# Eight products of zeros left out at the start of a four-layer transformer kernel

## The chip, the cores and the metric

The kernel runs on the 8 NeuronCores of one Trainium2 chip. All cores run one program, each on 2 of the 16 sequences, and no core talks to another. The metric is the device time of the slowest core, in microseconds (us). TensorE is called PE, its weight loads PEld, VectorE DVE, ScalarE ACT, GpSimd POOL, SyncE SP.

## The reference

The input is 16 sequences of 256 tokens of width 128, in float32. Four branches follow each other, each as

```
x = x + layernorm(branch(layernorm(x)))
```

1. softmax attention with 16 heads of width 64: `qkv = x @ w_qkv`, `softmax(q k^T * SCALE) @ v`, then `@ w_out + b_out`
2. a feed-forward layer with a shared expert and 8 routed ones (two per token), hidden width 256, SiLU gates
3. a linear attention with 16 heads of width 8, decayed by cumulated gates, as cumulative sums over positions
4. a feed-forward layer with 16 routed experts (two per token, chosen in groups) of inner width 64, with a shared one

The change lies ahead of the first branch's projections.

## The kernel before, in words

A core holds two streams (`n` = 0, 1), each a sequence of 256 tokens in two tiles of 128. Every stage has a helper on each engine, and at the end of each engine's block the helpers are called in an order written out by hand, one long list for each engine. Engines are in step through semaphores alone; each engine runs its list strictly in that order. Where a factor needs float32 accuracy it is split into a rounded part and a rest (`_hi`, `_lo`), and `product` (L170 to L182; its products are L175 and L180) adds three products, hi by hi and the two mixed ones.

What happens at the start, in the order in which it is needed:

- SP's list starts with the DMA of x of stream 0, then the parts of `w_qkv` (L441 to L450), x of stream 1, `w_out`, the small weights and the constants. ACT's list starts with two DMAs of its own, the identity and one key part (L1142, L1143).
- POOL clears `gate_a`, a tile of 128 x 256 that the routing of the second branch needs (`clear_gate_a`, L1348), and signals `gate_zeroed`. Then it makes `1/std` of stream 0 (L1359).
- DVE takes mean and variance of x (L1534, L1539), and with POOL's `1/std` makes y, the normed x (L1553).
- PE's list starts with `warm(0)` to `warm(7)`. Each waits for `gate_zeroed` and multiplies the cleared tile with itself in float32 (L507); nobody reads the result. The trace shows each as two MATMULs and two LDWEIGHTS, 16 of each in all. Its bank of PSUM is the one that `transpose_y(0, 0)` uses next, in PE's own order.
- Then PE transposes y (`transpose_y`, L516). ACT and DVE make `yT_hi` (L1000) and `yT_lo` (L1559) of it, and PE goes on with `project_qk(0)` (queries and keys of the first head pair), two `project_v`, `project_qk(1)`, `scores(0)` (L541) and so on. Their weights are split by ACT (`wv_hi` and others, L1115) and DVE as they land. DVE takes the rows' maxima of the scores (`neg_max`, L1641), ACT the exponentials (L1027).

In PE's block `take` waits until the bank's last reader is done, and `weights_ready` for a part of the weights.

Of the kernel before, what the change touches and what calls it, by code (L numbers as in the profile page):

```python
# [198 lines left out]
def build(nc, a, out):  # L199
    with ExitStack() as ctx:  # L200
# [270 lines left out]
        def _(pe):  # L471
            held, waited = {}, {}

            def take(what, *key, until):


                b = home(what, *key)
                for release in held.get(b, ()):
                    pe.wait_ge(*release)
                held[b] = until  # L480
                return bank[b]
# [22 lines left out]
            def warm(i):  # L504
                pe.wait_ge(gate_zeroed, 1)
                b = take("warm", until=[])
                pe.matmul(b[:, 0:N], gate_a[:, 0, :], gate_a[:, :, :].rearrange("p t d -> p (t d)"), start=True, stop=True)  # L507

            def transpose_y(stage, n):
                k = Y_NO[stage, n]  # L510
                if k == 0:
                    pe.wait_ge(const_loaded, 16)
                pe.wait_ge(y_ready, k + 1)
                b = take("y", stage, n, until=[(yT_lo_ready, k + 1)])
                for t in range(TT):
                    ins = pe.transpose(tile(b, t), y[:, n, t, :], ident)  # L516
                ins.then_inc(y_transposed, 1)
# [207 lines left out]
                    ins = pe.matmul(tile(b, t), tile(lin_oT[n], t), small[:, SMALL["woT"]], start=True, stop=True)  # L725
                ins.then_inc(lin_out_done, 1)

            warm(0)
            warm(1)
            warm(2)  # L730
            warm(3)
            warm(4)
            warm(5)
            warm(6)
            warm(7)
            transpose_y(0, 0)
            project_qk(0)
            project_v(0, 0)
# [1734 lines left out]
```

## Time and profile before

| | us |
|---|---|
| median of 3 runs | 203.69 (203.51 to 204.73) |
| profiled execution | 187.01 |
| span of its slowest core (core 6) | 185.1 |
| spans of all cores | 184.1 to 185.1 |
| PE busy in that span | 167.7 (91%) |
| DVE busy | 161.8 (87%) |
| ACT busy | 123.5 (67%) |
| POOL busy | 100.7 (54%) |

The profiled execution is a single one; its time beyond the span, 1.9 us, lies around the first and the last instruction of the slowest core. The busy time of PE is an overlap of pipelined instructions: a MATMUL of 0.28 us is followed by the next after 0.12 us. So the distance between two starts is the pace, and the busy share is no measure of what PE could still do. The column PEclk is the clock that the throttle's records show, as a share of 2.4 GHz.

### The profile page before, as it was taken

The page shows a single profiled execution, that of the slowest core. Times are in us where ns is not written, and L with a number is a line of the kernel's source. Part 1 is how long each engine was busy: PE and PEld are TensorE (multiplying, and loading weights), DVE is VectorE, ACT ScalarE, POOL GpSimd, SP SyncE. Part 2 cuts the span into 40 slices and gives each one's busy share as a digit, 9 for nine tenths or more (in the row PEclk, how much of TensorE's full clock was granted, in tenths as well). Part 3 has the DMA queues.
Part 4 walks back from the last instruction along what each step waited for, and adds up shares of the span by engine and source line. Part 5 has one row for each costly group of instructions (what it writes and reads, how often), then busy time and mean ns, then how long its engine had stood idle before and what let it go on. Part 6 is the DMA issues. An engine that isn't in the chain of part 4 may idle for free. (4 is left out here: it accounts for less than half of the span.)

```text
span 185.1 us, 4032 instructions; the slowest of 8 cores (184.1 to 185.1 us)
## 1 busy us (share of the span) xinstructions
PE 167.7 (91%) x1286; PEld 140.2 (76%) x1286; DVE 161.8 (87%) x498; ACT 123.5 (67%) x319; POOL 100.7 (54%) x134
## 2 busy tenths in 40 slices
PE   7779999999999999999999999997787996889880
PEld 6457787778798788888899999995362495878760
DVE  1379989997989999999999999998898879789995
ACT  3077999997999999984743545670140488998630
POOL 1107976865398687959454007404526626645741
PEclk9999999999999999999999999999997899999996
DMA  4796810003740004400000000000000000000001
GB/s 94 135 300 223 260 55 2 4 2 95 263 127 30 4 0 131 129 0 4 0 0 2 4 2 0 4 0 0 0 0 2 4 0 0 4 0 0 4 0 57
DMA packets 4164, 8.96 MB, mean 48 GB/s; under 512 B 432, under 2 KB 2096, under 8 KB 4144
## 3 DMA queue, kind: packets, MB, share of 16 engines
q1 hardware_dynamic: 3856, 8.58, 16.1%
q8 instruction: 10, 0.16, 0.4%
q10 hardware_dynamic: 288, 0.13, 0.3%
q14 instruction: 10, 0.08, 0.2%
HBM read 8.45 MB, written 0.26 MB: 47 GB/s over the span
## 5 line engine op out<-in xcount | busy, mean ns | idle before, releaser
L1385 POOL TENSOR_SCALAR probs<-probs,inv_sum 128x256 f32<-128x256 f32 x58 | 29.7, 527 | 11.3 <-DVE inv_sum L1646 11.2
L175 PE MATMUL bank<-yT_hi,up_hi 128*128 128x256 f32 x108 | 31.8, 295 | 1.7 <-ACT silu L1065 1.7
L1027 ACT ACTIVATE probs<-bank,neg_max 128x256 f32<-128x256 f32 x64 | 30.0, 492 | 2.0 <-DVE neg_max L1641 1.8
L180 PE MATMUL bank<-yT_lo,up_hi 128*128 128x256 f32 x108 | 30.3, 281 | 0.0
L180 PE MATMUL bank<-yT_hi,up_lo 128*128 128x256 f32 x108 | 30.2, 280 | 0.0
L175 PEld LDWEIGHTS bank<-yT_hi,up_hi 128*128 128x128 f32 x108 | 20.4, 189 | 2.8 <-ACT silu L1065 1.9
L1641 DVE TENSOR_REDUCE neg_max<-bank 128x2 f32<-128x512 f32 x32 | 21.3, 677 | 1.0 <-PE bank L541 0.9
L180 PEld LDWEIGHTS bank<-yT_lo,up_hi 128*128 128x128 f32 x108 | 20.3, 188 | 0.2 <-DVE yT_lo L1559 0.2
L180 PEld LDWEIGHTS bank<-yT_hi,up_lo 128*128 128x128 f32 x108 | 20.4, 189 | 0.0
L1140 ACT ACTIVATE hw_hi<-h 128x512 fp32r<-128x512 f32 (+1 forms) x24 | 14.6, 614 | 8.0 <-DVE h L1846 6.4
L1359 POOL TENSOR_TENSOR rstd_branch<-var_eps,const 128x2 f32<-128x2 f32 x8 | 6.7, 838 | 24.1 <-DVE var_eps L1543 24.1
L559 PE MATMUL bank<-const,probs 128*128 128x128 f32 x128 | 18.6, 276 | 0.3 <-POOL probs L1385 0.2
L1404 POOL TENSOR_TENSOR hw_lo<-h,hw_hi 128x256 fp32r<-128x256 f32 (+1 forms) x15 | 15.6, 1049 | 5.7 <-ACT hw_hi L1140 5.7
L559 PEld LDWEIGHTS bank<-const,probs 128*128 128x128 f32 x128 | 14.3, 141 | 2.8 <-issue 1.4
L572 PE MATMUL bank<-pT,values 128*64 128x256 f32 x128 | 16.3, 388 | 0.0
L1846 DVE TENSOR_TENSOR h<-bank,h 128x512 f32<-128x512 f32 x24 | 16.0, 682 | 0.2 <-PE bank L642 0.2
L1062 ACT ACTIVATE silu<-bank 128x512 f32<-128x512 f32 x18 | 10.7, 596 | 8.2 <-PE bank L180 4.9
L664 PE MATMUL bank<-hw_hi,down_hi 128*128 128x256 f32 x54 | 14.5, 289 | 0.0
L1027 ACT ACTIVATION_READ_ACCUMULATOR probs<-bank,neg_max 128x1 f32 x64 | 14.4, 225 | 0.0
L664 PE MATMUL bank<-hw_hi,down_lo 128*128 128x256 f32 x54 | 14.0, 281 | 0.0
L1373 POOL TENSOR_TENSOR h<-b_part,silu 128x512 f32<-128x512 f32 (+1 forms) x8 | 9.3, 1167 | 7.8 <-ACT silu L1065 3.7
L1127 ACT ACTIVATE pT<-bank 128x512 f32<-128x512 f32 x20 | 12.3, 614 | 0.7 <-PE bank L559 0.7
(224 smaller groups left out, 513.7 us busy)
## 6 DMA issues: line engine op xcount, KB each, us to landing
raw<-in_w SPq DMA_DIRECT2D x9, 576.0 KB, 4.5
raw<-in_w_qkv SPq DMA_DIRECT2D x4, 256.0 KB, 8.1
raw<-in_w_out SPq DMA_DIRECT2D x1, 512.0 KB, 7.2
small<-in_small SPq DMA_DIRECT2D x1, 431.0 KB, 7.8
raw<-in_w_qkv SPq DMA_DIRECT2D x2, 192.0 KB, 8.4
const<-in_const SPq DMA_DIRECT2D x1, 269.0 KB, 7.7
x<-in_x SPq DMA_DIRECT2D x2, 128.0 KB, 5.8
out<-x SPq DMA_DIRECT2D x4, 64.0 KB, 1.6
```

Source lines behind the costliest of these rows:

```text
L175: pe.matmul(out, wh, xh, start=start, stop=False)
L180: ins = pe.matmul(out, lhs, rhs, start=False, stop=(stop and i == 1))
L559: ins = pe.transpose(b[:, j * N + q * P:j * N + (q + 1) * P], probs[:, u % 4, q * N + j * P:q * N + (j + 1) * P], ident)
L572: ins = pe.matmul(b[DH * head:DH * head + DH, 0:N], v, pT[:, (2 * g + head) % 4, j * N:(j + 1) * N], start=(j == 0), stop=(j == 1))
L664: pe.matmul(b, w[:, s, :], hi[:, i * N:(i + 1) * N], start=(s == 0 and w is down_w[layer][0]), stop=False)
L1027: ins = act.activation(probs[:, u % 4, q * N:(q + 1) * N], at("score", u)[:, q * N:(q + 1) * N], ACT.Exp, bias=neg_max[:, u % 4, q:q + 1], ...
L1127: act.activation(pT[:, u % 4, :], at("t", u)[:, :], ACT.Copy).then_inc(made("t", u), 1)
L1140: act.activation(h_w[m % W_RING][0][:, 0:w], h[m % H_RING][:, 0:w], ACT.Copy).then_inc(made("h_hi", m), 1)
L1385: ins = pool.tensor_scalar(v, v, inv_sum[:, u % 4, q:q + 1], 1.0, ALU.mult, ALU.mult)
L1404: pool.tensor_tensor(h_w[m % W_RING][1][:, cols], h[m % H_RING][:, cols], as32(h_w[m % W_RING][0][:, cols]), ALU.subtract)\
L1641: dve.tensor_reduce(neg_max[:, u % 4, :], at("score", u)[:, :].rearrange("p (q k) -> p q k", q=2), AX, ALU.max, negate=True).then_inc(max_ ...
L1846: dve.tensor_tensor(v, g, v, ALU.mult).then_inc(h_done, 1)
```

## The change

The eight calls at the head of PE's list are left out. The helper `warm`, the clearing of `gate_a` and all other lists stay as they are.

```diff
@@ -725,14 +725,6 @@
                     ins = pe.matmul(tile(b, t), tile(lin_oT[n], t), small[:, SMALL["woT"]], start=True, stop=True)
                 ins.then_inc(lin_out_done, 1)
 
-            warm(0)
-            warm(1)
-            warm(2)
-            warm(3)
-            warm(4)
-            warm(5)
-            warm(6)
-            warm(7)
             transpose_y(0, 0)
             project_qk(0)
             project_v(0, 0)
```

## Rows read from the trace of the kernel before

**Rows 1.** Cores: span from the first to the last instruction, mean granted clock.

```profile
core 0: 184.2 us, clock 0.998
...
core 3: 185.0 us, clock 0.998
...
core 6: 185.1 us, clock 0.983
```

**Rows 2.** Timeline, core 6: start, us, engine, line, operation, count, [idle before, releaser].

```profile
1.10 5.43 PE L507 MATMUL bank<-gate 128*128 128x256 f32 x16 [1.10 <-POOL gate L1348]
...
6.07 0.60 DVE L1553 TENSOR_SCALAR y<-x,mean_var_y,rstd_y 128x128 f32<-128x128 f32 x2 [0.69 <-POOL rstd_y L1359]
...
6.82 0.41 PE L516 MATMUL bank<-const,y 128*128 128x128 f32 x2 [0.28 <-DVE y L1553]
...
8.21 0.36 PE L175 MATMUL bank<-yT_hi,wq_hi 128*128 128x256 f32 x1 [0.98 <-ACT yT_hi L1000]
```

**Rows 3.** Windows, L507, core 6: length, PE busy (instructions touched), PEclk, DMA, GB/s.

```profile
3.83:4.64 0.81, 0.81 (x3) 1.00 0.33 71
4.66:5.07 0.41, 0.41 (x3) 1.00 0.57 131
```

**Rows 4.** Windows of L507 on core 3.

```profile
5.54:6.37 0.83, 0.83 (x3) 1.00 0.53 65
...
7.05:7.47 0.42, 0.42 (x3) 1.00 0.69 205
```

**Rows 5.** Timeline, fourth query-key projection's first product: core 0, then core 6.

```profile
16.18 0.39 PE L175 MATMUL bank<-yT_hi,wq_hi 128*128 128x256 f32 x1 [0.51 <-DVE values L1932]
...
17.25 0.38 PE L175 MATMUL bank<-yT_hi,wq_hi 128*128 128x256 f32 x1
```

**Rows 6.** Timeline of core 3, y and its transposes.

```profile
6.11 0.60 DVE L1553 TENSOR_SCALAR y<-x,mean_var_y,rstd_y 128x128 f32<-128x128 f32 x2 [0.69 <-POOL rstd_y L1359]
...
7.48 0.38 PE L516 MATMUL bank<-const,y 128*128 128x128 f32 x2
```

**Rows 7.** Timelines of cores 0 and 2 (twice each), then windows of core 2.

```profile
137.47 0.71 PE L725 MATMUL bank<-small,lin_oT 128*128 128x128 f32 x4 [0.47 <-ACT lin_oT L1110]
...
137.78 1.06 PE L725 MATMUL bank<-small,lin_oT 128*128 128x128 f32 x4 [0.47 <-ACT lin_oT L1110]
...
145.34 0.51 PE L175 MATMUL bank<-yT_hi,up_hi 128*128 128x256 f32 x1
...
146.25 0.51 PE L175 MATMUL bank<-yT_hi,up_hi 128*128 128x256 f32 x1
...
138.00:139.00 1.00, 1.00 (x6) 0.50 0.00 0
...
143.00:144.00 1.00, 1.00 (x2) 0.50 0.00 0
```

**Rows 8.** Timeline of core 6, PE from the first projection to the end of scores(0).

```profile
8.53 0.28 PE L180 MATMUL bank<-yT_hi,wq_lo 128*128 128x256 f32 x1
8.64 0.28 PE L175 MATMUL bank<-yT_hi,wk_hi 128*128 128x256 f32 x1
...
9.98 0.50 PE L175 MATMUL bank<-wv_hi,yT_hi 128*128 128x512 f32 x1 [0.82 <-ACT wv_hi L1115]
...
11.27 0.40 PE L180 MATMUL bank<-wv_hi,yT_lo 128*128 128x512 f32 x1
11.51 0.39 PE L180 MATMUL bank<-wv_lo,yT_hi 128*128 128x512 f32 x1
...
13.94 0.39 PE L175 MATMUL bank<-yT_hi,wq_hi 128*128 128x256 f32 x1
```

**Rows 9.** Timeline of core 6, ScalarE and VectorE.

```profile
9.30 0.63 ACT L1115 ACTIVATE wv_hi<-raw 128x512 fp32r<-128x512 f32 x1 [1.65 <-DMA raw<-in_w_qkv]
...
14.38 0.68 DVE L1641 TENSOR_REDUCE neg_max<-bank 128x2 f32<-128x512 f32 x1
```

**Rows 10.** Timeline of core 1, its first product.

```profile
9.01 0.36 PE L175 MATMUL bank<-yT_hi,wq_hi 128*128 128x256 f32 x1 [0.98 <-ACT yT_hi L1000]
```

## The prediction

> **What bounds the kernel now.** I read the cores' spans first, then the timeline of the first 18 us on several cores, then the same instruction on different cores, early and late. The spans [rows 1] show that cores end up to 0.9 us apart although all run one program; the slowest, core 6, sets the time. The timeline of core 6's start [rows 2] shows what the change touches: PE is on the products of zeros from 1.10 for 5.43 us, while y, which PE has to transpose first, is made at 6.07 to 6.67. PE then stood idle for 0.28 us before the transposes, so on this core the zeros held nothing up. The first real product, at 8.21, comes 1.39 us behind the transposes, after ScalarE and VectorE have split yT.
>
> The next reading is the pace of the zeros. The printed clock is 1.00 from the first microsecond on, but on core 6 three of these instructions take 0.83 us of a window up to 4.64 and the same three take 0.41 us after it [rows 3]; on core 3 the slow pace lasts beyond 6.37 and the quick one is there by 7.05 [rows 4]. So TensorE starts at its lower level (1.2 GHz), and the products of zeros carry it to 2.4 GHz: 3.5 us after PE's first instruction on core 6, about 5.7 us after it on core 3. I take the pace, not the printed number, as the clock of this start.
>
> Last, how far a late start is carried. The same product (first of the fourth query-key projection) starts at 16.18 on core 0 and 17.25 on core 6 [rows 5], 1.07 us apart, and the spans end 0.9 us apart [rows 1]: nearly all of a delay at 17 us lasts to the end. Core 0 waited 0.51 us there on VectorE, core 6 not at all; the lagging core has no slack left to give.
>
> **The change, part by part.**
>
> *Removed: 16 MATMULs and their weight loads, with one wait on the zeroed gate.* Their 5.43 us [rows 2] lie where PE has nothing else to do. On core 6 that is worth 0. On core 3 the zeros took longer, y was ready at 6.71, and the transposes began only at 7.48 [rows 6]; on core 6 they followed y by 0.15 us, so core 3 is held up by 0.77 - 0.15 = 0.6 us, which it gets back. GpSimd's clearing of the gate stays, as the first routing needs it. No DMA, no other queue and no PSUM bank order changes.
>
> *What then runs at 1.2 GHz.* The transposes: no row shows this pair at the lower level; the nearest is the group of four f32 instructions of 128 columns of the linear layer's output, 0.71 us on core 0 at 2.4 GHz and 1.06 us on core 2 at 1.2 GHz [rows 7]. That is +0.35 us for four, so about +0.2 us for two, between 0 and the 0.35: the first product moves from 8.21 to 8.4 on core 6.
>
> From there to the end of the first scores PE does two query-key projections (12 products of 256 columns at 0.12 us: 8.53 to 8.64), two value projections (6 of 512 columns at 0.24 us: 11.27 to 11.51) and six pairs of score products of 256 columns, at the same pace [rows 8]: 1.4 + 1.4 + 0.7 + about 0.1 to change over = 3.6 us of work at 2.4 GHz. Today this stretch lasts from 8.21 to 13.94 = 5.7 us, as PE waits for weights for the other 2.1 us (0.82 us in one piece for wv_hi, which ScalarE can only split after its DMA, at 9.30 to 9.93) [rows 8, 9]. At 1.2 GHz the same work takes 7.2 us, so the waiting covers part of the loss, not all.
>
> *When the clock rises now.* The only rows on it are those of today's start. With the first product at 8.4, 3.5 us and 5.7 us later are 11.9 and 14.1.
> - Late rise on core 6: by 14.1 PE has had 5.7 us, of which 0.2 us goes to wv_hi (the first projection is done at 9.8, wv_hi serves PE at 9.98). 5.5 us at half pace do 2.75 of the 3.6 us; 0.85 are left, end 14.95 against 13.94: **+1.0 us**.
> - Early rise on core 6: 3.3 us at half pace do 1.65; 1.95 are left, end 13.85: **0**.
> - A core whose x lands late: core 1's first product is at 9.01 today [rows 10], so 9.2; late rise 14.9, 2.85 done, 0.75 left, end 15.65, against 13.94 on the core that is slowest today: **+1.7 us**.
>
> Each core has a rise of its own (cores 3 and 6 differ by 2.2 us), and the slowest of eight decides; so I take the late ends, between +1.0 and +1.7. VectorE's first maximum starts at 14.38, on the end of these scores plus the flight [rows 9], and cannot hide a delay. With nine tenths carried to the end (0.9 of 1.07): 1.4 x 0.9 = **+1.3 us**. Both ends stay for the range: 0 below, and above +1.7 with a longer low stretch (next part).
>
> A page puts a size on this. The Trainium skill, "TensorE: Matmul & The Clock Gate", Part 1, says that the number of matmuls before the rise varies from run to run and that for modelling the penalty of the ramp is under 1% of a typical kernel's span. The variation is what cores 3 and 6 show; by the rule the sum would be anywhere below 1.9 us, by the rows it is 1.3.
>
> The profiled execution took 187.01 us, its span 185.1 and 1.9 around it; the sum gives 188.3 there. The median of the timed runs is 203.69, 16.7 us more than the profiled one. Nothing in the profile says what that is made of; I take the same number of us onto it: 203.69 + 1.3 = 205.0.
>
> **The rivals.**
>
> *A second helping of the low clock.* The front of the real work is broken by waits, which the zeros were not, so the rise may come much later than 5.7 us. For: on core 2 the clock was at 0.50 from 138 to 144 although PE had work [rows 7], so work with gaps can sit at 1.2 GHz for 6 to 7 us. Against: at half pace the gaps of the start shrink (2.1 us become 0.2 us on core 6). If the low stretch lasts 3 us longer than the late end, half is lost: 1.0 to 1.7 plus 1.5, about +2.8 us, 206.5. A bound from the other side: on core 2 the low stretch cost little, since its lag behind core 0 was 0.31 us at 137.78 and 0.91 us at 146.25, thus 0.6 us, where VectorE set the pace.
>
> *Faster, because the zeros themselves are in the way.* Core 3's transposes wait 0.6 us for the zeros, and core 3 ends at 185.0, 0.1 us before the slowest [rows 1, 6]. If the clock rises by 11.9 on the lagging cores, or early weights are late enough to hide the slow products, only this gain is left: 0 on core 6, up to 0.6 us on a run where a held core is the slowest. It decides where the low stretch costs less than 0.6 us. Time about 203.4.
>
> *The change does nothing.* If the printed 1.00 were right from the start, there would be no ramp to lose. The halved time of equal instructions on one core [rows 3] speaks against it. 203.7.
>
> **How the numbers follow.** Forecast of +0.5 to +2.2 us around +1.3: 0.62. Longer low stretch: 0.22. Faster: 0.12. Nothing: 0.04. 1% is 2.04 us, about what a measurement of this kernel can tell from no change. Slower by over 1% is most of the second case (0.19) and the tail of the first where a late x meets a late rise (0.08): 0.27. Faster by over 1% would need 2 us, where 0.6 is the most that the zeros hold up: 0.03 for what I don't see. Within 1%: 0.70. The range leaves out the bottom of the faster case and the top of the longer stretch, and takes in that the runs shown lie 1.2 us apart: 203.4 to 206.9.
>
> **What would show each step.** The transposes should start about 0.15 us after y on every core, core 3's too. The first products should be about 0.23 us apart (256 columns), twice today's, and the pace should double on most cores between 11.9 and 15. The first scores should end 1 to 2 us later than 13.94 on the slowest core, and this lag should reach the end of the span nearly whole; behind 20 us all durations should be today's. I am wrong if the real products start at full pace, if the slow pace is still there at 17 us, or if the lag is gone by 30 us, which would mean that the attention's other engines had slack that the spread between today's cores does not show.

## The result and the profile after

The changed kernel is slower: over 20 runs its median is 189.16 us (188.25 to 190.01), and the ratio to the kernel before is 1.0083, 95% interval 1.0060 to 1.0107. That is +1.6 us on 189.16 / 1.0083 = 187.6 us. The 203.69 us that the prediction started from belongs to runs of some 203 us, in which two or more cores show, where the cores are listed, a mean clock of 0.81 to 0.85 (10 of the 20 runs of the kernel before, none of the changed kernel's, and nothing here explains why); the comparisons leave such runs out, and the kernel before then lies at 187.6. The profiled execution took 189.75 us against 187.01.

First the cores of the changed kernel (span, mean granted clock), to be held against [rows 1].

```profile
core 1: 188.0 us, clock 0.964
core 2: 185.1 us, clock 0.993
...
core 7: 186.5 us, clock 0.997
```

Seven cores end between 185.1 and 186.5, against 184.1 to 185.1 before. Core 1 ends 1.5 us behind all of them, and its clock is the lowest. So there are two things to find: what moved all cores, and what happened to core 1.

The first is at the start. Core 7 is the last of the seven; this is its timeline (start, us, engine, line, operation, count), with lines numbered eight lower behind the removed calls. It answers to [rows 2, 5, 8].

```profile
6.61 0.60 DVE L1545 TENSOR_SCALAR y<-x,mean_var_y,rstd_y 128x128 f32<-128x128 f32 x2 [0.28 <-POOL rstd_y L1351]
...
7.35 0.66 PE L516 MATMUL bank<-const,y 128*128 128x128 f32 x2 [7.35 <-DVE y L1545]
...
8.99 0.55 PE L175 MATMUL bank<-yT_hi,wq_hi 128*128 128x256 f32 x1 [0.98 <-ACT yT_hi L992]
...
9.34 0.42 PE L180 MATMUL bank<-yT_lo,wq_hi 128*128 128x256 f32 x1
9.56 0.41 PE L180 MATMUL bank<-yT_hi,wq_lo 128*128 128x256 f32 x1
...
11.26 0.63 PE L180 MATMUL bank<-wv_lo,yT_hi 128*128 128x512 f32 x1
11.69 0.63 PE L175 MATMUL bank<-wv_hi,yT_hi 128*128 128x512 f32 x1
...
14.38 0.52 PE L541 MATMUL bank<-qk_hi 64*128 64x256 f32 x2
14.74 0.28 PE L541 MATMUL bank<-qk_lo,qk_hi 64*128 64x256 f32 x2
14.86 0.28 PE L541 MATMUL bank<-qk_hi,qk_lo 64*128 64x256 f32 x2
...
15.42 0.39 PE L175 MATMUL bank<-yT_hi,wq_hi 128*128 128x256 f32 x1
...
18.64 0.39 PE L175 MATMUL bank<-yT_hi,wq_hi 128*128 128x256 f32 x1
```

Products of 256 columns are 0.22 us apart (9.34 to 9.56) where they were 0.11 to 0.12, those of 512 columns 0.43 us (11.26 to 11.69) where they were 0.24. The score products of 256 columns are 0.12 us apart from 14.74 on: the clock rose there, in the middle of the first scores. The printed clock, in a window of this core, is 1.00 all the same, as it was in [rows 3, 4]:

```profile
9.00:10.00 1.00, 1.00 (x5) 1.00 0.89 202
```

The first scores end at 15.42, against 13.94 on the core that was last before, and the fourth projection starts at 18.64 against 17.25: 1.39 us later. Core 7 ends at 186.5 against 185.1, 1.4 us later. From the fourth projection on, the whole lag is there at the end. On all eight cores the clock rose between about 12.0 and 14.7 us.

The second is in the linear attention. Windows of core 1 (length, PE busy and instructions touched, PEclk, DMA, GB/s), and the same instructions on cores 1 and 7.

```profile
136.00:137.00 1.00, 0.82 (x4) 0.89 0.00 0
...
138.00:140.00 2.00, 2.00 (x9) 0.50 0.00 0
...
147.00:148.00 1.00, 1.00 (x3) 0.99 0.06 16
```

```profile
133.95 0.44 PE L516 MATMUL bank<-const,y 128*128 128x128 f32 x2 [0.54 <-DVE y L1545]
...
134.18 0.44 PE L516 MATMUL bank<-const,y 128*128 128x128 f32 x2 [0.54 <-DVE y L1545]
...
147.68 0.51 PE L175 MATMUL bank<-yT_hi,up_hi 128*128 128x256 f32 x1
...
149.09 0.51 PE L175 MATMUL bank<-yT_hi,up_hi 128*128 128x256 f32 x1
```

Core 1 is at 133.95 and 149.09, core 7 at 134.18 and 147.68. Core 1 was 0.23 us ahead and is 1.41 us behind after ten microseconds at 1.2 GHz: the fall cost it 1.64 us. In the kernel before core 2 had a shorter one, 0.6 us dear [rows 7].

Core 1 is not the only one. Shorter falls in the same stretch are on cores 4 and 5 of the changed kernel and on cores 2, 4 and 6 of the kernel before. First core 6 of the kernel before, its slowest, then core 5 of the changed one:

```profile
142.00:144.00 2.00, 2.00 (x3) 0.50 0.01 4
...
140.00:144.00 4.00, 2.97 (x8) 0.50 0.00 0
```

What a fall costs can be read from the way between the fourth projection and the end. On cores without one it takes 167.8 to 168.0 us. With about 3 us at the low clock it takes 167.9 to 168.2, with about 7 us 168.4 to 168.5, and with the ten of core 1 169.7. So a short fall costs next to nothing, and the cost grows faster than its length.

### The profile page after: what moved, and what is told of

The parts are those of the page before. It is cut to its first block and busy times, and to the rows that moved or that the text cites. A ratio compares the mean times of both kernels' runs of the same rounds, so it can differ in the third digit from the quotient of the medians.

```text
span 188.0 us, 4000 instructions; the slowest of 8 cores (185.1 to 188.0 us)
## 1 busy us (share of the span) xinstructions
PE 166.0 (88%) x1270; PEld 140.1 (75%) x1270; DVE 162.2 (86%) x498; ACT 123.8 (66%) x319; POOL 100.8 (54%) x134
## 5 line engine op out<-in xcount | busy, mean ns | idle before, releaser
L559 PEld LDWEIGHTS bank<-const,probs 128*128 128x128 f32 x128 | 14.4, 141 | 2.8 <-issue 1.4
L1019 ACT ACTIVATION_READ_ACCUMULATOR probs<-bank,neg_max 128x1 f32 x64 | 14.7, 230 | 0.0
L664 PE MATMUL bank<-hw_hi,down_hi 128*128 128x256 f32 x54 | 14.5, 289 | 0.0
L1629 DVE TENSOR_TENSOR qk_lo<-bank,qk_hi 128x512 fp32r<-128x512 f32 x16 | 10.9, 682 | 3.1 <-ACT qk_hi L1012 3.0
```

The lines of the kernel that those rows point to most:

```text
L559: ins = pe.transpose(b[:, j * N + q * P:j * N + (q + 1) * P], probs[:, u % 4, q * N + j * P:q * N + (j + 1) * P], ident)
L664: pe.matmul(b, w[:, s, :], hi[:, i * N:(i + 1) * N], start=(s == 0 and w is down_w[layer][0]), stop=False)
L1019: ins = act.activation(probs[:, u % 4, q * N:(q + 1) * N], at("score", u)[:, q * N:(q + 1) * N], ACT.Exp, bias=neg_max[:, u % 4, q:q + 1], ...
L1629: dve.tensor_tensor(qk[g % 2][1][:, :], at("qk", g)[:, :], as32(qk[g % 2][0][:, :]), ALU.subtract).then_inc(qk_lo_done, 1)
```

## The experiments

Two theories stand for the start. **Ramp**: the loss is the lower clock over the first real products; ahead of them the zeros had carried it up. **First use**: the zeros paid for something that TensorE's first instructions cost once. For where the time goes: **carried whole** against **slack** in the attention. For core 1: **fall**, a loss of its own, against **rare**.

### Eight products of 8 columns

```diff
-  pe.matmul(b[:, 0:N], gate_a[:, 0, :], gate_a[:, :, :]..., start=True, stop=True)
+  pe.matmul(b[:, 0:8], gate_a[:, 0, :], gate_a[:, 0, 0:8], start=True, stop=True)
```

> The eight products of zeros stay in their place, but each has 8 columns in place of 256. Theory 'ramp' (the loss is TensorE's lower clock over the first real products, as only sustained work carries it up): the products are over in well under 2 us, the clock rises only between 11.8 and 15 us as in the changed kernel, and the time is that of the changed kernel, +1.5 us on the kernel before (ratio 1.008). Rival 'first use' (the zeros pay for something that the first instructions on TensorE cost once, and the clock is beside the point): the time is that of the kernel before (ratio 1.000).

Measured: ratio 1.0085 (1.0035 to 1.0135), the changed kernel's 1.0083. Timeline of core 0:

```profile
1.10 3.58 PE L507 MATMUL bank<-gate 128*128 128x8 f32 x16 [1.10 <-POOL gate L1348]
...
7.07 0.66 PE L516 MATMUL bank<-const,y 128*128 128x128 f32 x2 [2.38 <-DVE y L1553]
8.71 0.55 PE L175 MATMUL bank<-yT_hi,wq_hi 128*128 128x256 f32 x1 [0.98 <-ACT yT_hi L1000]
...
14.41 0.28 PE L541 MATMUL bank<-qk_lo,qk_hi 64*128 64x256 f32 x2
14.53 0.28 PE L541 MATMUL bank<-qk_hi,qk_lo 64*128 64x256 f32 x2
```

TensorE's first instructions are made as before, with the same weight loads, and yet the first projection is slow (0.55 us for its first product, against 0.36 in [rows 2]) and the quick pace comes at 14.4. First use falls; ramp stands. That they would be over in under 2 us was wrong: the sixteen took 3.58 us, and all the same did not lift the clock. On all eight cores the transposes took 0.66 us.

### Four products

```diff
-            warm(4)
...
-            warm(7)
```

> Four products of zeros in place of eight; they end at about 4.5 us, just when the earliest cores rose before (4.5 to 4.9 us on three of eight). Theory 'ramp': on most cores the clock has not risen when they end, and on the slowest core nothing is won: +1.2 to +1.5 us on the kernel before (1.006 to 1.008). Rival 'each product ahead is worth its share': half of the loss, +0.8 us (1.004).

Measured: 1.0056 (1.0016 to 1.0097). The interval holds both forecasts, so the time decides nothing. The trace of core 3 shows more than was asked (windows as above, then its timeline):

```profile
7.00:8.00 1.00, 0.41 (x2) 1.00 0.73 133
8.00:9.00 1.00, 0.15 (x1) 0.94 1.04 273
9.00:10.00 1.00, 1.00 (x5) 0.50 1.00 306
```

```profile
1.10 3.78 PE L507 MATMUL bank<-gate 128*128 128x256 f32 x8 [1.10 <-POOL gate L1344]
7.46 0.41 PE L516 MATMUL bank<-const,y 128*128 128x128 f32 x2 [2.58 <-DVE y L1549]
8.85 0.53 PE L175 MATMUL bank<-yT_hi,wq_hi 128*128 128x256 f32 x1 [0.98 <-ACT yT_hi L996]
```

The transposes at 7.46 run at full pace (0.41 us for two, 0.66 on core 7 above), so the clock had risen here, behind four products that themselves ran at half pace; by 9 us, after the idle time, it had fallen again, just as the real products began. To rise is not enough: the clock has to last until there is work. This is one core: on the other seven the transposes took 0.66 us, so the clock had not risen by then, as ramp expected, and the latest core at the fourth projection is one of these seven (core 7, at 18.29; core 3 is at 17.59). The last window also serves as a check on the pace: PE touches five products in that microsecond at a printed 0.50, as core 7 of the changed kernel did at a printed 1.00.

### Six products

```diff
-            warm(6)
-            warm(7)
```

> Six products of zeros in place of eight: they end at 6.2 us at the latest, before y is ready on most cores, so that no transposes are held up. Theory 'ramp': cores whose clock rises by 6.2 us start as before, the others as in the changed kernel; with eight cores some core is late in about half of the runs, so +0.3 to +1.0 us on the kernel before (1.002 to 1.005), between eight and four products. Rival 'the zeros are in the way' (the two last products cost more by holding the transposes up than they give): under 1.000.

Measured: 1.0027 (0.9991 to 1.0064), as ramp forecast, though not clear of no change. The reason was another one than expected. Core 7, timeline and windows:

```profile
1.10 4.36 PE L507 MATMUL bank<-gate 128*128 128x256 f32 x12 [1.10 <-POOL gate L1346]
7.52 0.62 PE L516 MATMUL bank<-const,y 128*128 128x128 f32 x2 [2.06 <-DVE y L1551]
9.12 0.55 PE L175 MATMUL bank<-yT_hi,wq_hi 128*128 128x256 f32 x1 [0.98 <-ACT yT_hi L998]
```

```profile
7.00:8.00 1.00, 0.48 (x2) 0.79 0.75 128
8.00:10.00 2.00, 1.02 (x5) 0.50 1.00 278
```

This is not a core whose clock rose late: its twelve instructions took 4.36 us, where they took 5.49 us on cores 1 and 5, whose pace did not rise in them. The printed clock falls inside 7 to 8 us, after 2.06 us without work, and the first real product runs slow. In this execution the clock fell between 7.6 and 10.1 us on four of the eight cores (0, 2, 5, 7), and two of them are the last ones at the fourth projection (core 7 at 18.70, core 5 at 17.93, the others at 15.89 to 17.32). So the last two of the eight products pay here by filling the time until the transposes and less by lifting the clock. Whether their holding the transposes up on some cores costs less than the hole, the time does not show clearly: 1.0027 leans that way, and the interval reaches 0.9991.

### Sixteen products

```diff
+            warm(8)
...
+            warm(15)
             transpose_y(0, 0)
```

> Sixteen products of zeros in place of eight. The clock rises as before (4.5 to 6.9 us), but the zeros hold the transposes up until about 9.5 to 11 us, so the first product starts at 11 to 12.3 us in place of 7.9 to 9.0, at full clock. Theory 'carried whole' (a lag of the slowest core at 17 us reaches the end): the waits for weights of the start fall away, the first scores end 2.0 to 2.5 us later than before on the slowest core, and the time is +2.0 to +2.4 us (1.011 to 1.013). Rival 'slack' (the attention's other engines swallow a late start, and the changed kernel lost its time elsewhere): under +0.8 us.

Measured: 1.0099 (1.0064 to 1.0133), +1.9 us on 187.6, a little under the forecast of +2.0 to +2.4, and far from slack's. Core 7:

```profile
1.10 9.88 PE L507 MATMUL bank<-gate 128*128 128x256 f32 x32 [1.10 <-POOL gate L1356]
10.81 0.38 PE L516 MATMUL bank<-const,y 128*128 128x128 f32 x2
12.18 0.36 PE L175 MATMUL bank<-yT_hi,wq_hi 128*128 128x256 f32 x1 [0.98 <-ACT yT_hi L1008]
...
16.23 0.39 PE L175 MATMUL bank<-yT_hi,wq_hi 128*128 128x256 f32 x1
...
19.53 0.39 PE L175 MATMUL bank<-yT_hi,wq_hi 128*128 128x256 f32 x1
```

The first product starts at 12.18, 4 us later than core 6's 8.21 [rows 2], and runs at full clock. The first scores end at 16.23, 2.3 us after 13.94, since the weights have landed by then and the waits of the start are gone. The fourth projection is 2.28 us later than core 6's 17.25 [rows 5], and this core ends at 187.6, 2.5 us later. Its clock was low for a while in the linear attention, though (the window below, on core 7). Core 6, on which the clock stayed up there, starts its fourth projection at 19.36 and ends at 187.2: 2.11 us and 2.1 us later than core 6 of the kernel before. A late start with no slow clock in it is carried to the end as well.

```profile
144.00:146.00 2.00, 2.00 (x4) 0.50 0.01 4
...
19.36 0.39 PE L175 MATMUL bank<-yT_hi,wq_hi 128*128 128x256 f32 x1
...
core 6: 187.2 us, clock 0.991
core 7: 187.6 us, clock 0.982
```

### The changed kernel with zeros in the linear attention

```diff
+            def fill():
+                weights_ready(gate_b_zeroed, 1)
+                b = take("fill", until=[])
+                pe.matmul(b[:, 0:N], gate_b[:, 0, :], gate_b[:, :, :].rearrange("p t d -> p (t d)"), start=True, stop=True)
...
             lin_cross(0)
+            fill()
             transpose_y(2, 1)
+            fill()
...
             lin_sum(0, 1)
+            fill()
...
             lin_cross(1)
+            fill()
+            fill()
             lin_state(1, 0, 0)
+            fill()
             lin_state(1, 0, 1)
+            fill()
```

> The changed kernel with seven products of zeros of 256 columns put into TensorE's waits in the linear attention, at 133 to 146 us (one behind each of five steps, two behind the cross product of the second stream). In the profiled run of the changed kernel the clock fell there on core 1 from 136.8 to 147.0 us, and that core ended 1.5 us behind the next. Theory 'fall': the fall adds to the slowest core in most runs, and with the zeros the clock stays up there: the cores' spans draw together, -0.8 us on the changed kernel, thus +0.7 us on the kernel before (1.004). Rival 'rare': the fall costs little on the median: the zeros give nothing, or lengthen the waits by 0.1 to 0.3 us, thus +1.5 to +1.8 us.

Measured: 1.0026 (0.9994 to 1.0059), 1.1 us less than the changed kernel. Cores, and a window of core 1:

```profile
core 1: 186.4 us, clock 0.995
...
core 7: 184.8 us, clock 0.993
```

```profile
134.00:138.00 4.00, 3.71 (x18) 1.00 0.00 0
```

In the linear attention no core's clock falls any more in this profile, and in none of the 12 runs has a core a mean clock under 0.992 (core 1 above had 0.964). The slowest core ends at 186.4. Fall stands; the interval leaves out what rare forecast.

### The kernel before with the same zeros

> The kernel before, its eight products of zeros in place, with the same seven products of zeros in the waits of the linear attention. Theory 'fall' (the fall of the clock there costs the slowest core in most runs of either kernel, and the front's loss is a matter of its own): -0.7 to -1.0 us on the kernel before (ratio 0.995 to 0.996), and the distance to the changed kernel with the same seven products stays at the front's 1.2 to 1.5 us. Rival 'the two share a cause' (the fall comes only where the start was slow): no gain here, 1.000.

The edit is that of the last experiment, made to the kernel before. Measured: 0.9974 (0.9941 to 1.0007), about -0.5 us; the gain is smaller than forecast, and its interval holds both the forecast and the rival's 1.000. What speaks against the rival is that the kernel before, whose start is quick, has falls of its own, as shown above. Slowest core, and a window of it:

```profile
core 5: 185.0 us, clock 0.994
```

```profile
138.00:142.00 4.00, 3.63 (x16) 1.00 0.00 0
```

The two kernels with the fall taken away differ by 1.0026 / 0.9974 = 1.0052, 1.0 us; the slowest cores of their profiles by 186.4 - 185.0 = 1.4 us. That is an estimate of the front by itself; the two intervals leave about 0.9 us of doubt on the 1.0. The runs as they stand agree with it: a long fall (some core at a mean clock of 0.968 or below) was in 13 of 20 runs of the changed kernel and in 11 of 30 of the kernel before, and the runs without one have medians of 188.4 and 187.3 us, 1.1 us apart, those with one 189.7 and 188.2. The remaining 0.2 to 0.6 us of the 1.6 us would be what the fall weighs more in the changed kernel. With sixteen products no run of 10 had a long one, though two cores of the profile had short ones. Whether and why the fall depends on how the kernel starts was not settled; so few runs could differ by chance.

### Six products, two more behind the transposes, and the zeros of the linear attention

```diff
             warm(5)
-            warm(6)
-            warm(7)
             transpose_y(0, 0)
+            fill0()
+            fill0()
```

`fill0` is `fill` on the cleared `gate_a`; the rest is the kernel of the experiment ahead of this one, with six of its eight products.

> Six products of zeros ahead of the transposes and two behind them, in the wait for yT, with the seven of the linear attention. If the hold of 0.6 us on late cores such as core 3 counts, this is 0.1 to 0.3 us faster than the kernel before with the seven alone (0.994 to 0.995 on the kernel before); if the pause of the transposes already lets the clock of late cores stay low, the two last products run at 1.2 GHz, hold the first real product up by 0.5 us and it is 0.2 to 0.6 us slower than that kernel (0.997 to 0.999).

Measured: 0.9976 (0.9948 to 1.0004), the same as with eight products in a row; the 0.1 to 0.3 us that I hoped for cannot be seen. The number lies in the band of the other forecast (0.997 to 0.999), but its reason does not show: the two products and the first real one run at full pace on core 0, and on all eight cores the first real one takes 0.35 to 0.36 us. Where zeros filled the time behind the transposes, no clock fell at the start.

```profile
7.20 1.03 PE L511 MATMUL bank<-gate 128*128 128x256 f32 x4
8.34 0.36 PE L175 MATMUL bank<-yT_hi,wq_hi 128*128 128x256 f32 x1
```

It and the kernel of the experiment ahead of it are clearly faster than the changed kernel (0.9974 and 0.9976 against 1.0083), and not clearly faster than the kernel before.

## Why the prediction was right or wrong

**The step that failed is the last addition.** The sum of +1.3 us was put on 203.69, the median of the three runs shown, though the profile from which all its terms came had taken 187.01. I had noted that nothing in the profile explained the 16.7 us between them and added across all the same. What the runs showed in its place is a base of 187.6, 16.1 us lower. With +1.3 on it the sum gives 188.9; measured were 189.16, +1.6. The predicted 205.0 and its whole range lie on the wrong base.

**The direction and most of the mechanism held.** The transposes start 0.14 us after y on core 7 (6.61 + 0.60 to 7.35), and core 3, which the zeros had held up [rows 6], is no longer held. Slower transposes were put at +0.2 us: they take 0.66 us where they took 0.41. The first product was expected at 8.4 to 9.2 and is at 8.09 to 8.99, the latest on core 7. The pace is halved as forecast, and rises at about 14.5 there, within the 11.9 to 15 given, as on the other cores. One reading was off without a consequence: the slow window of core 6 in [rows 3] is 0.81 us, and the 0.83 that the prediction gives for it is core 3's [rows 4].

**The end of the first scores** was forecast as +1.0 to +1.7 us on the slowest core and is 15.42 - 13.94 = +1.5. At the fourth projection it is +1.39.

**What is carried** was taken as nine tenths, from two cores of one run [rows 5, 1]. From the fourth projection on it was all of it: 1.39 us at 18.64, 1.4 us at the end, and with the sixteen products 2.11 us became 2.1 on core 6. Core by core it is plainer: wherever the clock stayed up in the linear attention, the way from there to the end took 167.8 to 168.0 us, before, after and with sixteen products, from a start at 16.11 as from one at 19.36. What little slack there is lies ahead of that point, on the early cores: core 0 of the kernel before waited 0.51 us for VectorE there. A miss of a tenth.

**The fall in the linear attention was mis-sized.** Its row stood in the prediction [rows 7], but only as a price of 1.2 GHz and as a low bound of 0.6 us for the rival "second helping". That this stretch was a loss of its own, up to 1.64 us on a core, and might weigh more in the changed kernel, is not in the sum. Behind 20 us all durations were to be those of the kernel before; on core 1, from about 136.8 to 147 us, they were not. By the estimate above it is the 0.2 to 0.6 us between the front's own price and the measured 1.6. So the sum's +1.3 came near to the measured +1.6 partly by luck: it has no term for a loss that the measured number holds.

**The rivals.** The second helping at the front did not come in the changed kernel: no profiled core's rise was later than the end of its first scores. It does come where too few zeros leave a hole (four and six products). "The zeros are in the way" found no support: without the zeros the kernel is slower, and with six, where two fewer can hold the transposes up, it was not faster. That the change does nothing is out by the halved pace, though the printed clock is 1.00 at that place as well.

Of the Trainium skill's rule ("TensorE: Matmul & The Clock Gate", Part 1) that the ramp's penalty is under 1% of a typical kernel's span, the runs show 0.83% (0.60 to 1.07), with the fall in it.

## What to carry to other kernels

Work without a use at the head of an engine's list can be worth its place: here leaving eight products of zeros out costs 1.6 us, most of it because the rest of the kernel does not win back what the start loses. They have to lift the clock and then to reach to the first real work; look for the pace of equal instructions on both sides of the gap. And add a predicted difference to the time of the execution from which its terms were read; a median far from that time is a question to settle first.

## What the runs showed of the hardware

- The clock printed for a stretch ahead of the first change was 1.00 while equal products ran at half pace (0.22 us where 0.12 is the full pace). The pace of a repeated instruction is the better reading there.
- Products of zeros lift the clock, but sixteen instructions of 8 columns, with 3.58 us of busy time, did not.
- On core 1 the clock fell in the linear attention, in a microsecond in which PE showed 0.82 us of busy time. On core 7 of the kernel with six products it fell, at the start, behind a pause of 2.06 us. Seven products of zeros in the waits kept the clock up in this stretch on all eight cores.
- Time at the low clock is not lost at a fixed rate: in the linear attention about 3 us of it cost a core 0.3 us at the most, ten cost 1.6 to 1.8.
